# More warm-up products on TensorE, and two in the gap behind the first transposes, in a layer of attention and soft mixture of experts

## The edit

`WARM_UP` goes from 12 to 15. The loop of the warm-up products becomes a function, and two such products are put behind the transposes of the own tokens, after the signal that the transposes are done and ahead of qkv0. They read the identity and write `ring`, and nobody reads what they write.

```diff
-WARM_UP = 12
+WARM_UP, FIRST_FILL = 15, 2
...
+            def products(count):
+
+                for n in range(count):
+                    nc.tensor.matmul(ring[:, n % RING_SLOTS, 0, 0:P], ident[:], ident[:], start=True, stop=True)
+
...
                     last = nc.tensor.transpose(dst[:, t * P:(t + 1) * P], src, ident[:])
                 last.then_inc(bank_filled, 1)
+                if n == 0:
+                    products(FIRST_FILL)
...
             pe.wait_ge(ident_out, 2)
-            for n in range(WARM_UP):
-                nc.tensor.matmul(ring[:, n % RING_SLOTS, 0, 0:P], ident[:], ident[:], start=True, stop=True)
+            products(WARM_UP)
```

## The computation

```python
# x: (8, 512, 128), w_qkv: (384, 128), w_proj: (128, 128), phi: (128, 64, 32), W: (64, 128, 128), b: (64, 128)
xn = layernorm(x)
# attention, 16 heads of 8
qkv = xn @ w_qkv.T                       # q, k, v per head
q, k = rms_norm(q), rms_norm(k)
attn = softmax(q @ k.T * 8 ** -0.5)
y = attn @ v
Vn = v / max(norm(v), 1e-12)
y = y - sum(y * Vn) * Vn
attention = y @ w_proj.T
# soft mixture of 64 experts with 32 slots each
logits = einsum('bmd,dnp->bmnp', xn, phi)
dispatch = softmax(logits, axis=0)       # over the 8 batches
combine = softmax(logits.reshape(8, 512, 2048), axis=-1)
slots = einsum('bmd,bmnp->bnpd', xn, dispatch)
out = einsum('bnpd,bmnp->bmd', einsum('bnpd,nde->bnpe', slots, W) + b, combine)
return x + attention + out
```

## Where the time went without the edit

| | before |
|---|---|
| median of 3 runs | 170.71 us (170.59 to 190.4) |
| the profiled execution's own time | 170.39 us |
| its span, the slowest of 8 cores (core 4) | 168.6 us |
| spans of the 8 cores | 167.5 to 168.6 us |
| busy, of the slowest core's span | PE 96%, DVE 85%, ACT 83%, POOL 9% |

### One profiled run, no edit

One profiled execution on the slowest core, in us unless ns is written; L12 is line 12 of the kernel. 1 busy time (PEld: TensorE's weight loads), 2 busy tenths in 40 slices (PEclk: granted clock), 3 DMA queues, 4 the chain that ended last, 5 costly groups with the idle time before them and its releaser, 6 DMA issues.

```text
span 168.6 us, 2854 instructions; the slowest of 8 cores (167.5 to 168.6 us)
## 1 busy us (share of the span) xinstructions
PE 162.0 (96%) x1020; PEld 120.3 (71%) x1020; DVE 143.3 (85%) x242; ACT 139.3 (83%) x154; POOL 15.9 (9%) x31
## 2 busy tenths in 40 slices
PE   6889979999999999999999999999999999999993
PEld 6678867764657767587868585857885488899893
DVE  0798999999999998989759999599995989999314
ACT  3157978999999989998999889989998999995400
POOL 4307810350200000000000000000000000000000
PEclk9969999999999999999999999999999999999999
DMA  5894750000029300000006000000000600000002
GB/s 147 214 301 172 136 93 0 0 0 0 6 76 282 140 0 6 0 0 0 4 0 249 0 0 0 4 0 2 0 0 4 229 19 4 0 2 4 0 0 62
DMA packets 5293, 9.09 MB, mean 54 GB/s; under 512 B 416, under 2 KB 3232, under 8 KB 4768
## 3 DMA queue, kind: packets, MB, share of 16 engines
q1 hardware_dynamic: 5280, 8.91, 18.4%
HBM read 8.65 MB, written 0.26 MB: 53 GB/s over the span
## 4 chain that ended last, share of the span: by engine, by line
PE 86%; DVE 8%; DMA 2%; ACT 1%; POOL 1%; issue 1%; DVEq 0%; POOLq 0%
PE ring L273 17%; PE ring L275 15%; PE ring L274 15%; PE pvb L374 9%; PE ring L452 6%; PE ring L360 4%; PE pvb L452 2%; PE bank L393 2%; PE bank L406 2%; PE bank L395 2%; PE bank L300 2%; PE bank L394 2%; DMA x<-x_own 2%; DVE xn_other L652 1%; DVE work L684 1%; PE bank L384 1%
## 5 line engine op out<-in xcount | busy, mean ns | idle before, releaser
L736 DVE SCALAR_TENSOR_TENSOR acc<-E,acc 128x1024 f32<-128x1024 f32 x48 | 58.1, 1219 | 6.8 <-ACT E L551 6.3
L551 ACT ACTIVATE E<-ring 128x1024 f32<-128x1024 f32 x56 | 56.1, 1031 | 3.5 <-PE ring L275 2.8
L273 PE MATMUL ring<-phi_h,xT_h 128*128 128x512 f32 x112 | 45.7, 408 | 0.0
L275 PE MATMUL ring<-phi_h,xT_l 128*128 128x512 f32 x112 | 43.8, 391 | 0.0
L274 PE MATMUL ring<-phi_l,xT_h 128*128 128x512 f32 x112 | 43.7, 390 | 0.0
L544 ACT ACTIVATE probs<-ring 128x1024 f32<-128x1024 f32 x32 | 31.6, 1033 | 2.1 <-PE ring L360 1.3
L273 PEld LDWEIGHTS ring<-phi_h,xT_h 128*128 128x128 f32 x112 | 21.0, 188 | 7.6 <-ACT E L551 2.1
L275 PEld LDWEIGHTS ring<-phi_h,xT_l 128*128 128x128 f32 x112 | 21.0, 188 | 4.7
L274 PEld LDWEIGHTS ring<-phi_l,xT_h 128*128 128x128 f32 x112 | 21.1, 188 | 3.8
L374 PE MATMUL pvb<-probs,V 128*32 128x512 f32 x128 | 16.2, 601 | 0.0
L452 PE MATMUL ring<-y,LT 128*128 128x129 f32 x96 | 13.2, 275 | 0.0
(11 more groups left out here) (125 smaller groups left out, 223.0 us busy)
## 6 DMA issues: line engine op xcount, KB each, us to landing
W_sb<-W SPq DMA_DIRECT2D x4, 1024.0 KB, 6.5
W_sb<-x_rest SPq DMA_DIRECT2D x7, 256.0 KB, 7.9
acc<-phi SPq DMA_DIRECT2D x4, 256.0 KB, 6.5
y<-b SPq DMA_DIRECT2D x4, 256.0 KB, 6.5
x<-x_own SPq DMA_DIRECT2D x1, 256.0 KB, 3.1
out<-x SPq DMA_DIRECT2D x4, 64.0 KB, 1.6
work<-wq_t SPq DMA_DIRECT2D x1, 192.0 KB, 5.2
wp<-wp_t SPq DMA_DIRECT2D x1, 64.0 KB, 7.3
```

Source lines behind the costliest of these rows:

```text
L273: nc.tensor.matmul(dst, st_h, mv_h, start=True, stop=False)
L275: return nc.tensor.matmul(dst, st_l, mv_h, start=False, stop=True)
L551: nc.scalar.activation(E[:, d % E_RING, :], src, ACT.Exp).then_inc(ring_read, 1)
L736: nc.vector.scalar_tensor_tensor(out=dst, in0=E[:, d % E_RING, :], scalar=MOST, in1=dst, op0=ALU.min, op1=ALU.add).then_inc(sum_out, 1)
```

## Timing with the edit

The edit hardly moved the run time (-0.36%).

The kernel with the change takes 169.87 us (median of 7 runs, 169.78 to 170.17), the kernel before 170.68 us (median of 7 runs) beside it. The ratio is 0.9964, with a 95% interval of 0.995 to 0.9977: a gain of about 0.6 us, small but clear of the noise.

A forecast was written before the change was run, and what follows sets the result against it. TensorE from stackT0 on bounds the kernel. Core 4: 168.6 - 0.76 + 0.4 = 168.2; core 1: 167.5 + 1.0 = 168.5; core 5: 168.8. Slowest stays near 168.6 to 168.8, so 170.8 us was predicted, range 170.0 to 171.6.

The forecast's parts named there:

- Where the time is decided: TensorE is busy almost without a gap from stackT0, the first stack transposes; the change acts only through that start.
- What the lost clock costs: On cores 0, 2 and 4, qkv products at 1.2 GHz for about 3.3 us start stackT0 about 0.76 us later.
- That the cores which had kept the clock would pay it back: Six more warm-up passes start the transposes about 1.0 us later on cores 1 and 5, giving 168.5 and 168.8 us.
- How often the slowest core had lost the clock: Forecast took one execution: cores 0, 2 and 4 lose the clock, the other five keep it.
- The term: Warm-up running into the transposes: six more passes cost 0.8 to 1.4 us, about 1.0 later on core 1.
- the 0.66 us of idle time: TensorE's idle time behind the warm-up on core 4, to be filled by added passes; transposes start 0.2 to 0.6 later.

## Looking back

### Why the prediction was wrong

**Where the time is decided: right.** The prediction said that TensorE is busy almost without a gap from the first transposes of the q and k stack on, so that only the start of that step matters. In the profile after the change the slowest core started it at 23.30 us and ended at 168.0; before, the slowest started it at 24.08 and ended at 168.6. On all 16 cores of these two profiles the end lies 144.5 to 144.7 us behind that start.

**What the lost clock costs: right.** It was put at 0.76 us, from one core that lost it and one that didn't. Measured from the start of the normalization of the core's own tokens to that step, a core with the clock takes 16.56 us where neither a transfer nor the warm-up holds it, one that lost it took 17.29 to 17.33 before the change and 17.28 with the two products behind the transposes alone: 0.72 to 0.77 us. The spans of many runs agree: over the 34 runs of the kernel before on one chip, cores with a mean clock above 0.99 had a median of 167.8 us, those between 0.985 and 0.99 had 168.6.

**That the cores which had kept the clock would pay it back: wrong, and this is the step that failed.** The prediction priced six more passes (a warm-up product stands in the trace as two) at 0.8 to 1.4 us and let the transposes of two cores start about 1.0 us later, which gave 168.8 us for the slowest. In the profile after, the first qkv product came 2.18 or 2.19 us behind the start of the normalization on all 8 cores, the same as before: the delay was zero. The slowest core was 168.0 us. In a second profile of the change, core 1 was held 0.41 us and core 6 0.08, and neither was the slowest. Two things had been left out:

- The passes were priced at the mean pace of the whole warm-up, 0.21 to 0.23 us. The clock rises in the midst of it, and passes added at its end run mostly at the pace behind the rise, 0.11 us, which makes 0.67 us for six. The 0.14 us that the prediction read for the last passes of one core was itself a mean over both paces. All 30 took 4.96 to 6.13 us in that profile, where the prediction's terms make 5.9 to 6.9.
- The transposes are four, each waiting for its piece of the normalization, which hands out a piece about every 0.25 us (four in 1.11 us). A warm-up that runs into them holds only the first ones, and the last piece still sets the end. On the slowest core the transposes began late, at 7.49 us, and then took 0.74 us where 1.00 is usual.

The term isn't empty, only mis-sized. With 15 products and none behind the transposes one core was held 0.66 us, and with 21 products and two behind the transposes seven were held, by 1.0 to 2.1 us, where the kernel took 171.14 us. A small slip beside it: 0.8 to 1.4 us less the 0.66 us of idle time makes 0.1 to 0.7 us for the core that had lost the clock, not 0.2 to 0.6; the forecast doesn't hang on it.

**How often the slowest core had lost the clock: not asked.** The prediction took three cores of one execution and moved each. Over 56 runs of the kernel before on two chips, 55 had at least one core with a mean granted clock of 0.99 or less, and such a core was the slowest in 53. 183 of 448 cores were such (41%). In 12 of these runs one core stood at 0.979 or 0.980, about twice the loss; its span was 169.4 to 170.0 us and the run took 171.15 to 171.80. The one execution that the prediction moved had none of these. With the change there were none in 144 cores of 18 runs.

**The main cause of the measured outcome** is that the change keeps TensorE at 2.4 GHz through the qkv products on every core, where before nearly every run had a slowest core that fell to 1.2 GHz and reached the attention scores about 0.75 us later. In both profiles of the change the median qkv product of 128x384 took 0.34 us on all 16 cores; in the profile before it took 0.52 us on three of the 8. The gain of the time is near that price: 0.72 us between the medians of the undisturbed runs beside the first measurement (0.61 us by the ratio), 0.50 in the second. That it is smaller fits that cores with the whole clock come next in line: in the profile before, two that had waited for other batches' tokens ended at 168.2 and 168.4 us, beside the 168.6 of the slowest. How much of the gain this takes away was not measured.

The three further warm-up products alone left no core of 88 with a lost clock and gave 0.9952 of the time before (0.9932 to 0.9971); the two products behind the transposes alone left 13 of 184 and gave 0.9981 and 0.9976, of which only the second is clear of no change. The whole change gave 0.9964 and 0.9969. That the two products add anything to the three isn't shown: the intervals overlap. The opposite, that the three add to the two, rests on the count of lost clocks (0 of 144 against 13 of 184) and on the runs that hold one, which took 170.64 to 171.47 us where the others took 169.70 to 170.25. The mean clock can't count a core that was never given the full clock, as said below; in the profiles of the kernels with 12 or more products no such core was seen.

The Trainium skill, on its page "TensorE: Matmul & The Clock Gate", in "What's actually happening", says that the throttled state is the default and that activity releases it. The traces agree: passes start every 0.21 us at the beginning of the warm-up and every 0.11 later, and in the profile with nine warm-up products, 4.21 us of work, seven of eight cores had still not been given the full clock when the qkv products ran, while the eighth had lost it again.

What stays open is how much idle time a core may have. Idle times of 0.43 and 0.69 us on either side of the transposes took the clock, 0.31 and 0.69 didn't; 0.68, 0.24 and 0.18 took it, 0.87, 0.24 and 0.19 on another core of the same execution didn't, nor did 0.75 and 0.69 with 15 products. The length of the gaps isn't enough to tell. By the starts of the warm-up passes, the cores that kept it with 0.87 and 0.75 us had been given it near 5.1 and 4.5 us, the three that lost it in the profile before near 5.5 to 6.0, so where the gaps lie behind the rise may matter; but a core with 0.61 and 0.24 us behind a rise near 6.1 kept it too, and no run here placed the gaps on purpose.

### What to carry to other kernels

Where all cores wait for the slowest, a loss that strikes one core in two or three at random costs nearly as much as one that strikes all (with nine warm-up products every core of the profile ran the qkv products at the low clock, and the time was 1.0001 of before): count over many runs how often the slowest core has it, and don't average it. Price filler work at the pace that holds where it is added, and ask what the step behind it really waits for: a step fed in pieces hides a late start. Warm-up work is free only up to the arrival of the data: 15 products gained 0.3 to 0.5% here, 21 lost it all again.

### What the runs showed of the hardware that had not been expected

- The clock column shows 1.00 for a core that was never given the full clock. With nine warm-up products a core with PEclk 1.00 over 8 to 13 us ran its qkv products every 0.32 us, each 0.52 us long, the same as a core with 0.50 for most of that stretch. A core whose mean clock reads 1.000 can have lost as much as one with 0.990; the duration of a known product tells it (0.34 us or 0.52 us for 128x384).
- The moment of the rise varied from core to core by over 2 us in one execution with the same work from the same start: near 4.4 us on one core and near 6.8 on another.
- The same power on GpSimd, on 128x4 numbers, took 1.03 us on some cores and 1.44 on another of one execution, which moved the start of the normalization. Where a core's start was late, the idle time in TensorE grew, and on one such core the clock was lost for a further 0.72 us; on another, with an idle time of 0.61 us against 0.68, it was not.
